# Softmax weights kept unnormalised in float32, with the sums taken by a column of ones

**Profile.** One profiled execution on the slowest core, in us unless ns is written; L12 is line 12 of the kernel. 1 busy time (PEld: TensorE's weight loads), 2 busy tenths in 40 slices (PEclk: granted clock), 3 DMA queues, 4 the chain that ended last, 5 costly groups with the idle time before them and its releaser, 6 DMA issues.

```text
span 490.1 us, 23304 instructions; the slowest of 8 cores (478.2 to 490.1 us)
## 1 busy us (share of the span) xinstructions
PE 441.3 (90%) x8768; PEld 348.7 (71%) x8782; DVE 398.7 (81%) x1424; ACT 386.1 (79%) x1562; POOL 280.9 (57%) x430
## 2 busy tenths in 40 slices
PE   9898889999999989999989889898898989898884
PEld 4566566777878767877777767677776868777663
DVE  2664799899899966697999899998999698999622
ACT  3576368798889956877898898989899698988844
POOL 0500579666587754475876587775877565666100
PEclk9665688888888875595999999999999699999777
DMA  7700022140112230121130222311212310001000
GB/s 167 226 2 1 1 68 74 57 129 28 55 57 58 60 106 20 28 62 52 56 130 28 58 67 58 113 58 42 75 56 61 107 30 25 24 25 31 21 1 16
DMA packets 22863, 28.60 MB, mean 58 GB/s; under 512 B 4192, under 2 KB 20960, under 8 KB 22752
## 3 DMA queue, kind: packets, MB, share of 16 engines
q1 hardware_dynamic: 22752, 27.10, 19.1%
HBM read 18.24 MB, written 0.20 MB: 38 GB/s over the span
## 4 chain that ended last, share of the span: by engine, by line
PE 61%; ACT 17%; DVE 11%; issue 9%; DMA 1%; SPq 1%; DVEq 0%; POOL 0%; ACTq 0%
PE PS L616 12%; PE PS L634 9%; PE PS L521 7%; PE PS L534 6%; ACT L863 5%; PE PS L564 4%; ACT heads L836 3%; PE PS L658 3%; PE PS L587 3%; PE PS L665 3%; PE PS L549 2%; PE PS L390 2%; DVE rt L1015 2%; ACT sq L786 2%; ACT pe L811 2%
## 5 line engine op out<-in xcount | busy, mean ns | idle before, releaser
L1174 POOL TENSOR_TENSOR rsum<-rt 128x256 f32<-128x256 f32 (+1 forms) x144 | 100.4, 717 | 70.0 <-DVE rt L1015 36.6
L1162 POOL TENSOR_TENSOR sq_lo<-sq 128x256 bf16<-128x256 f32 (+1 forms) x144 | 91.1, 641 | 57.1 <-ACT sq L786 56.0
L811 ACT ACTIVATE pe<-sh,rn 128x64 f32<-128x64 f32 x288 | 96.7, 337 | 1.8
L836 ACT ACTIVATE heads<-PS 64x128 f32<-64x128 f32 (+1 forms) x288 | 75.3, 261 | 17.6 <-PE PS L616 13.5
L616 PE MATMUL PS<-pT,v_before 32*128 32x64 bf16 x1584 | 77.8, 197 | 4.7 <-ACT heads L836 4.2
L616 PEld LDWEIGHTS PS<-pT,v_before 32*128 32x128 bf16 x1584 | 59.3, 96 | 27.1 <-issue 15.2
L616 PE MATMUL PS<-pT,v_own 32*128 32x64 bf16 x1584 | 76.9, 195 | 0.0
L786 ACT ACTIVATE sq<-PS 128x256 f32<-128x256 f32 (+1 forms) x144 | 52.8, 368 | 26.3 <-PE PS L521 24.2
L521 PE MATMUL PS<-xs,w_qkv 128*128 128x128 bf16 (+1 forms) x864 | 73.1, 228 | 0.3
L616 PEld LDWEIGHTS PS<-pT,v_own 32*128 32x128 bf16 x1584 | 62.1, 98 | 0.0
L1004 DVE STREAM_SHUFFLE partner<-PS 128x256 f32<-128x256 f32 (+1 forms) x144 | 60.8, 422 | 0.0
(11 more groups left out here) (116 smaller groups left out, 972.9 us busy)
## 6 DMA issues: line engine op xcount, KB each, us to landing
w_qkv<-in_w_qkv SPq DMA_DIRECT2D x48, 192.0 KB, 2.8
v_before<-v_own SPq DMA_DIRECT2D x72, 96.0 KB, 2.0
wo<-in_wo SPq DMA_DIRECT2D x6, 512.0 KB, 4.6
w<-in_w SPq DMA_DIRECT2D x6, 384.0 KB, 5.0
v_before<-v_own SPq DMA_DIRECT2D x48, 32.0 KB, 1.9
w<-in_w SPq DMA_DIRECT2D x6, 192.0 KB, 5.2
rot<-in_rot SPq DMA_DIRECT2D x1, 768.0 KB, 6.5
wq_a_sb<-in_wq_a SPq DMA_DIRECT2D x1, 256.0 KB, 3.1
```

Source lines behind the costliest of these rows:

```text
L811: last = act.activation(pe_[:, n % R3, cols], sh[:, n % R3, cols], ACT.Exp, scale=rn[:, n % R4, 2 * j + h:2 * j + h + 1], accum_out=total[ ...
L836: last = act.activation(dst[:, g:], src[:, g:], ACT.Copy)
L1162: pool.tensor_tensor(pairs_of(sq_lo[:, n % R3, c, :])[:, :, u:], pairs_of(words)[:, :, u:], pairs_of(part(words, HIGH))[:, :, u:], ALU.sub ...
L1174: pool.tensor_tensor(pairs_of(rsum[:, n % R4, c, :])[:, :, u:], turned_by(0), turned_by(1), ALU.add).then_inc(rotsum[c], 1)
```

**Old kernel.**

| what | value |
| --- | --- |
| three timed runs | 497.96 us median, 491.41 lowest, 498.12 highest |
| span of the profiled execution, slowest core (its own device time was not kept apart) | 490.1 us |
| spans of all 8 cores | 478.2 to 490.1 us |
| PE busy | 441.3 us, 90% |
| DVE busy | 398.7 us, 81% |
| ACT busy | 386.1 us, 79% |
| GpSimd (POOL) busy | 280.9 us, 57% |
| chain that ended last | PE 61%, ACT 17%, DVE 11%, issue 9% |

**Task.**

```python
def local_attention(q, k, v):           # windows of 32
    ...
    sim = jnp.einsum('bhwie,bhwje->bhwij', bq, bk2) * QK_SCALE
    sim = jnp.where(mask, -jnp.finfo(sim.dtype).max, sim)
    attn = jax.nn.softmax(sim, -1)
    out = jnp.einsum('bhwij,bhwje->bhwie', attn, bv2)
    ...
for i in range(6):
    x = attn_layer(shift_tokens(x), Wqkv[i], q_scale[i], k_scale[i], Wo[i]) + x
    x = ffn_layer(shift_tokens(x), ln_g[i], ln_b[i], W1[i], b1[i], W2[i], b2[i]) + x
```

**Modification.** The exponentials are no longer divided by their sum, nor split into two bf16 words. They are turned as float32 and become the loaded weights of float32 products with the values, window by window (32 keys by 32 queries). The values carry a 65th column of ones, so each product also yields the sum of the exponentials. The output lies by query; VectorE takes the reciprocal of the sum and scales the output while it copies it from PSUM; TensorE turns it back with two transposes, and one copy stores the heads. The mask products get a function of their own, ahead of the mix, and the whole mix runs ahead of the scores. The lines that begin with # only name the engine.

```diff
--- before.py
+++ after.py
-        total = sb("total", [P, R3, 4])
-        pn = sb("pn", [P, R2, COLS])
-        v_own = sb("v_own", [P, V_RING, COLS])
-        v_before = sb("v_before", [P, BEFORE_RING, COLS])
+        v_own = sb("v_own", [P, V_RING, 4, HD + 1])
+        v_before = sb("v_before", [P, BEFORE_RING, 4, HD + 1])
+        mixed_sb = sb("mixed_sb", [P, R2, COLS])
...
# TensorE
-            def scores(n):
-
-                l, s, qd = place(n)
-                pe.wait_ge(keys_ready, n + 1)
-                pe.wait_ge(rotsum[0], n + 1)
+            def masks(n):
+
+                l, s, qd = place(n)
                 if n:
 
                     pe.wait_ge(shifted, n)
...
+            def scores(n):
+
+                l, s, qd = place(n)
+                pe.wait_ge(keys_ready, n + 1)
+                pe.wait_ge(rotsum[0], n + 1)
...
-                words = lambda a: a.bitcast(BF16).rearrange("k (c e) -> k c e", e=2)
-                p = words(pT[:, n % R3, :]).rearrange("k (h j o q) e -> k j o e h q", h=2, j=2, o=2)
-                v = (words(v_before[:, n % BEFORE_RING, :]), words(v_own[:, n % V_RING, :]))
+            def mix(n):
+
+                l, s, qd = place(n)
+                pe.wait_ge(turned, n + 1)
+                pe.wait_ge(v_moved[n % V_RING], moves(n))
+                if n:
+                    pe.wait_ge(scaled, n)
+                if n < FILLED:
+                    keep_clock(B_MIX, 2)
+                p = pT[:, n % R3, :].rearrange("k (h j o q) -> k j h o q", h=2, j=2, o=2)
+                v = (v_before[:, n % BEFORE_RING, :, :], v_own[:, n % V_RING, :, :])
                 for j in range(2):
-                    for g in range(2):
-                        w = 2 * half + g
-                        if s + w == 0:
-                            continue
-                        k = slice(WIN * w, WIN * (w + 1))
+                    for h in range(2):
+                        i = 2 * j + h
                         for side in range(2):
-                            for i, (a, b) in enumerate(PARTS):
-                                last = pe.matmul(PS[:, B_MIX + g, j * 2 * WIN:(j + 1) * 2 * WIN],
-                                                 v[side][k, j * P:(j + 1) * P, a], p[k, j, side, b],
-                                                 start=(side == 0 and i == 0), stop=(side == 1 and i == 2))
-                last.then_inc(mixed[half], 1)
+                            for w in range(WINDOWS):
+                                k = slice(WIN * w, WIN * (w + 1))
+                                alone = s + w == 0
+                                if alone and side == 0:
+                                    continue
+                                last = pe.matmul(PS[k, B_MIX, i * (HD + 1):(i + 1) * (HD + 1)], p[k, j, h, side], v[side][k, i, :],
+                                                 start=(side == 0 or alone), stop=(side == 1), skip_group_check=True)
+                last.then_inc(mixed, 1)
+
+            def turn_back(n):
+
+                pe.wait_ge(scaled, n + 1)
+                if n:
+                    pe.wait_ge(heads_kept, n)
+                for j in range(2):
+                    last = pe.transpose(PS[:, B_T, j * P:(j + 1) * P], mixed_sb[:, n % R2, j * P:(j + 1) * P], ident[:, :])
+                last.then_inc(turned_back, 1)
...
-                unit(step, -3, mix, 1)
+                unit(step, -3, turn_back)
                 chunk(step, 1, out_project, 0)
                 fill(step)
+                unit(step, 0, masks)
+                unit(step, -2, mix)
                 unit(step, 0, scores)
...
-                unit(step, -2, mix, 0)
                 unit(step, 2, sum_squares)
...
# ScalarE
                         last = act.activation(pe_[:, n % R3, cols], sh[:, n % R3, cols], ACT.Exp,
-                                              scale=rn[:, n % R4, 2 * j + h:2 * j + h + 1], accum_out=total[:, n % R3, i:i + 1])
+                                              scale=rn[:, n % R4, 2 * j + h:2 * j + h + 1])
...
-                for h in range(2):
-                    f = slice(h * HD, (h + 1) * HD)
-                    src = PS[f, B_MIX:B_MIX + 2, 0:4 * WIN].rearrange("p g (j h q) -> p g j h q", j=2, h=2)[:, :, :, h, :]
...
-                    last = act.activation(dst[:, g:], src[:, g:], ACT.Copy)
-                last.then_inc(heads_kept[half], 1)
+                act.activation(heads[:, 2 * qd:2 * qd + 2, tokens(s)], pairs_of(PS[:, B_T, 0:COLS]), ACT.Copy).then_inc(heads_kept, 1)
...
# VectorE
+            dve.memset(v_own[:, :, :, HD:HD + 1], 1.0)
...
-            def divide(n):
-                dve.wait_ge(recips, n + 1)
-                dve.tensor_tensor(by_head(pn[:, n % R2, :]), by_head(pe_[:, n % R3, :]),
-                                  rtotal[:, n % R2, :].unsqueeze(2).to_broadcast([P, 4, 2 * WIN]), ALU.mult).then_inc(normed, 1)
-
-            def lower_probs(n):
-                dve.wait_ge(normed, n + 1)
-                words = pn[:, n % R2, :]
-                dve.tensor_tensor(part(words, LOW), words, part(words, HIGH), ALU.subtract).then_inc(probs, 1)
...
+            by_value = lambda: PS[:, B_MIX, 0:4 * (HD + 1)].rearrange("p (i e) -> p i e", e=HD + 1)
+
             def invert_sums(n):
+                dve.wait_ge(mixed, n + 1)
+                dve.reciprocal(rtotal[:, n % R2, :].unsqueeze(2), by_value()[:, :, HD:]).then_inc(recips, 1)
+
+            def scale_heads(n):
+                dve.wait_ge(recips, n + 1)
...
+                dve.tensor_tensor(mixed_sb[:, n % R2, :].rearrange("p (i d) -> p i d", d=HD), by_value()[:, :, 0:HD],
+                                  rtotal[:, n % R2, :].unsqueeze(2).to_broadcast([P, 4, HD]), ALU.mult).then_inc(scaled, 1)
...
-                unit(step, -1, invert_sums)
+                unit(step, -2, invert_sums)
                 chunk(step, 3, ln_shift)
                 unit(step, 0, shift)
-                unit(step, -1, divide)
+                unit(step, -2, scale_heads)
                 chunk(step, 4, next_x)
                 unit(step, 3, swap, 1)
-                unit(step, -1, lower_probs)
+                unit(step, -1, turn)
                 unit(step, 3, cosines, 0)
                 unit(step, 2, lower_norms)
                 unit(step, 3, swap, 0)
-                unit(step, -1, turn)
...
# GpSimd
-            def lower_values(n):
-                pool.wait_ge(v_raw, n + 1)
-                words = v_own[:, n % V_RING, :]
-                pool.tensor_tensor(part(words, LOW), words, part(words, HIGH), ALU.subtract).then_inc(v_parts, 1)
...
-                unit(step, 1, lower_values)
```

More of the change, by code:

```diff
@@ L235, in build @@
         A_Q, A_K, A_V, A_S, A_T, A_MIX, A_END = 0, 4, 7, 0, 4, 6, 7
-        B_PROJ, B_NORM, B_S, B_MIX, B_F = 0, 2, 3, 5, 7
+        B_PROJ, B_NORM, B_S, B_MIX, B_T, B_F = 0, 2, 3, 5, 6, 7
         SUMSQ = slice(COLS, COLS + 8)
@@ L260, in build @@
         scored = sem("scored"); peaks = sem("peaks"); shifted = sem("shifted"); exps = sem("exps")
-        recips = sem("recips"); normed = sem("normed"); probs = sem("probs"); turned = sem("turned")
-        v_proj = sem("v_proj"); v_raw = sem("v_raw"); v_parts = sem("v_parts")
+        turned = sem("turned"); mixed = sem("mixed"); recips = sem("recips"); scaled = sem("scaled")
+        turned_back = sem("turned_back"); heads_kept = sem("heads_kept")
+        v_proj = sem("v_proj"); v_raw = sem("v_raw")
         v_moved = [sem(f"v_moved_{i}") for i in range(V_RING)]
-        mixed = [sem("mixed_01"), sem("mixed_23")]; heads_kept = [sem("heads_kept_01"), sem("heads_kept_23")]
         f_wo = sem("f_wo"); f_res = sem("f_res"); f_cent = sem("f_cent"); f_sq = sem("f_sq"); f_var = sem("f_var")
@@ L367, in _ @@
                 l, s, qd = place(n)
-                sp.wait_ge(v_parts, n + 1)
-                sp.dma_start(v_before[WIN:P, n % BEFORE_RING, :], v_own[0:P - WIN, n % V_RING, :]).then_inc(v_moved[n % V_RING], 16)
+                sp.wait_ge(v_raw, n + 1)
+                sp.dma_start(v_before[WIN:P, n % BEFORE_RING, :, :], v_own[0:P - WIN, n % V_RING, :, :]).then_inc(v_moved[n % V_RING], 16)
                 if s < CHUNKS - 1:
-                    sp.dma_start(v_before[0:WIN, (n + QUADS) % BEFORE_RING, :], v_own[P - WIN:P, n % V_RING, :]).then_inc(v_moved[n % V_RING], 16)
+                    sp.dma_start(v_before[0:WIN, (n + QUADS) % BEFORE_RING, :, :], v_own[P - WIN:P, n % V_RING, :, :]).then_inc(v_moved[n % V_RING], 16)
                 k = n % LAYER_UNITS
@@ L591, in scores @@
                 last.then_inc(scored, 1)
-            def mix(n, half):
+            def mix(n):
                 l, s, qd = place(n)
[L596 to L604, removed]
-                words = lambda a: a.bitcast(BF16).rearrange("k (c e) -> k c e", e=2)
-                p = words(pT[:, n % R3, :]).rearrange("k (h j o q) e -> k j o e h q", h=2, j=2, o=2)
-                v = (words(v_before[:, n % BEFORE_RING, :]), words(v_own[:, n % V_RING, :]))
```

(68 more changed lines are left out.)

**Outcome.** Run time went up by 2.9%.

The changed kernel took 510.17 us (median of 4 runs, 509.50 to 515.16) beside 497.52 us for the kernel before (491.41 to 498.12). The ratio is 1.029, with a 95% interval of 1.019 to 1.039: slower, though this comparison alone doesn't settle whether by over 2%. A second comparison on another occasion gave 507.63 us beside 492.39 us, ratio 1.036 (1.028 to 1.044), which does. Medians here are over all runs, while ratios and intervals leave out the runs that fell in the chip's slower state, with the cores of one half long and at a lower clock.

The account below looks back on a forecast made before the run. The prediction took PE to become the limit: half of its 0.6 us waiting a unit won, less 0.1 us added work, gives 0.2 us over 72 units, 14 us off 491.4. It forecast 478 us, range 458 to 508.

Parts of the forecast that it names:

- What bounds the kernel: Steady stretch: DVE 56.2, ACT 55.5, PE 53.5 us busy of 60; PE becomes the limit, about 5.0 of 5.45 a unit.
- What the change saves on VectorE and ScalarE: Per unit, VectorE falls by about 0.6 us (divide and split gone, scaling added), ScalarE by over 1 us.
- What the change costs on TensorE: Per unit, the mix goes from 1.08 to 0.9 us and two turns back add 0.3: a rise of 0.1 us.
- The waiting that was to be won: PE's waiting in the steady stretch, 6.5 us of 60, about 0.6 us a unit; half was expected to go.
- The way to the other side: Mix's float32 products at half the scores' pace, 1.8 us: PE 5.9 a unit, kernel about 525 us; slower overall 0.24.
- The size of the gain: Whole kernel: 0.2 us a unit over 72 units, 14 us, from 491.4 to about 478 us.

**Why the prediction was wrong.**

The main cause of the measured outcome: the change also moved work in the schedule. The whole mix now runs ahead of the scores and of the spread of the norms, right after VectorE's turn. That closes a loop through two engines in every unit: turn (VectorE), mix, scores and spread of the norms (TensorE), keys, sines, peaks, shift, scaling, swap and the next turn (VectorE). VectorE's wait for the norms rose from 8.6 to 64.6 us. With the mix alone moved back to its late place in the step, same arithmetic, the kernel took 482.26 us, 0.976 of the kernel before that ran beside it, where the changed one took 1.029 and 1.036 in two comparisons; the wait was 3.3 us. Between cores at like granted clocks (0.935 to 0.955) that one line is worth 25 us: 473.7 us where the changed kernel took 498.9 and the kernel before 473.1. With the mix ahead of the spread of the norms but behind the scores the time was still 495.2 us, with the mix just behind the spread 476.9 us.

**What bounds the kernel: half right.** I read three nearly full engines (56.2, 55.5 and 53.5 of 60 us), took busy time for what bounds the kernel, and so named TensorE as the limit once the others have less to do. That came true only where the mix is late: there 73% of the chain that ended last lies on TensorE, in the changed kernel 53%. The Trainium skill says in "Perfetto Trace Analysis", Identifying the Most-Contended Engine, that the engine with the highest occupancy is the most contended and is to be optimised first. Here VectorE's busy time fell by 41.8 us and ScalarE's by 77.5 us while the kernel became 2.9% slower, so the measurement decides against using that alone. The same page, under Optimization Strategy, tells the reader to find the gaps on the engine in question and what blocks it; the trace agrees, as the 64.6 us of VectorE's waits point to the cause that the moved mix then showed.

**What the change saves on VectorE and ScalarE: right.** I forecast VectorE down by 0.6 us in each of the 72 units, and it fell by 41.8 / 72 = 0.58; ScalarE was to fall by over 1 us and fell by 77.5 / 72 = 1.08. The scaling cost 0.42 us for my 0.4, the copy of the heads 0.38 for 0.4.

**What the change costs on TensorE: too low, about half.** I put the new mix at 0.9 us and the turn back at 0.3, a rise of 0.1 us a unit. The mix took 1.03 to 1.10 us for 64 instructions, and the turn back 0.22 to 0.28 us from its start to the next group's, so about 1.33 us in place of 1.08: a rise of about 0.25. Between two cores at the same clock (0.926 before, 0.925 after) TensorE's busy time rose by 14.3 us, 0.20 a unit. The part that I missed is at most 9 us over 72 units, a third of the miss of about 28 us between the forecast gain of 14 us and a measured loss of about 14. It doesn't set the time either: with the mix late in the step all this work is there and the loss is gone. I had also taken the scores' pace from the length of their record, 0.45 us, which holds the last product's way through the array; from start to start they take 0.39 us for 32.

**The waiting that was to be won: the step that failed.** I wrote that of PE's waiting of about 0.6 us a unit half would go. It grew instead, from 57.2 to 72.4 us over the span, on cores at the same clock. I had treated idle time as slack that lighter engines return, and summed each engine's work, without tracing what each moved instruction now waits for and who now waits for it. The diff showed both moves: the mix went ahead of the scores and the spread of the norms, and the turn ahead of the cosines. Moving the turn back to its old place in the changed kernel cost another 54.5 us at like clocks, 0.76 us a unit for about 1.1 us of other work in between, which shows that the loop had little slack.

**The way to the other side: wrong mechanism.** I named float32 products on four array tiles at half the scores' pace, 1.8 us and 525 us in all. They took 1.03 us, 16 ns an instruction beside the scores' 12, so 1.3 times the scores' time and not twice. The kernel did end on that side, but for the other reason. The Trainium skill ("TensorEngine Tiling (Array Packing)", Available Configurations and Key Properties) counts 16 tiles in the 32x32 mode and has different tiles work in parallel. That products in turn on four tiles took less than twice the time of the scores', which use eight, agrees with it as far as these rows go: they don't tell what sets either pace.

**The size of the gain: met only by luck, and in another schedule.** With the mix late in the step, the new arithmetic gives 0.976 of the kernel before (0.964 to 0.988); my 478 us beside the 491.4 us that I started from is 0.973. That doesn't confirm the sum. At like clocks the late mix and the kernel before take about the same, 473.7 beside 473.1 us at 0.935 to 0.955 and 481.0 beside 483.9 us at 0.90 to 0.92. Most of the gain came with a higher granted clock, 0.938 on average over all cores and runs beside 0.913, for which my sum had no term. The 0.2 us a unit that I had forecast as TensorE's waiting won back, less its added work, isn't there.

**What to carry to other kernels.**

When engines run fixed lists in order, a moved line has two prices: its own time, and the loop that it may close. Before summing busy time, follow one unit around: from each new or moved instruction to what it waits for, to what stands behind it in the same list, and to who waits for that, until the path is back where it began. If that path crosses two engines and its length is over the period of a unit, its length becomes the period, whatever the busy shares say. In this kernel the remedy was to place the consumer late, behind the instruction that frees the other engine.

Before a per cent or two is credited to a change, compare cores that were granted like clocks. Here a loss of 25 us at like clocks showed as 13 to 15 us in the times of the changed kernel, and with the late mix a gain of 2.4% in the times was next to nothing at like clocks.

**What the runs showed of the hardware.**

Float32 products of 32 x 32 weights with 65 columns, in turn on the four diagonal tiles, issued at 16 ns an instruction (64 in 1.03 us, from their start to the next group's); the scores' 64 x 32 tiles with 64 columns took 12 ns (32 in 0.39 us).

Within one kernel, cores at a lower granted clock took longer. The kernel before averaged 473.1 us at 0.935 to 0.955 (13 cores) and 483.9 us at 0.90 to 0.92 (51 cores); the changed kernel 498.9 us (38 cores) and 506.8 us (5 cores).

The granted clock did not follow PE's busy share. With the turn late it was 0.97 in the stretch from 240 to 300 us with PE busy for 44.4 us of 60; in the kernel before with half its mix moved early it was 0.74, between the level of 1.2 GHz (0.5) and that of 2.4 GHz (1.0), with PE busy for 48.2 us. That mean is made of both levels, as two stretches of 2 us of the latter kernel show (busy of PE, PEld, DVE, ACT, GpSimd; then clock and DMA):

```profile
300.00:302.00 2.00, 0.37 (x22) 0.25 (x14) 2.00 (x9) 1.89 (x11) 2.00 (x3) 1.00 0.35 98
302.00:304.00 2.00, 1.74 (x58) 1.33 (x58) 0.52 (x2) 0.42 (x3) 0.85 (x2) 0.51 0.00 1
```

The clock fell behind a stretch in which PE was nearly idle, 0.37 us of 2 busy. With the turn late PE was busy for 0.45 us from 240 to 242 us, and the clock stayed at 1.00 behind it. What sets it is left open.
